# A residual linear layer's base as two slices of seven block products, transposed, beside the slices of the expert layer

### Which function is being tuned?

```python
expert = argmax(cond_8, -1)                       # one expert for each of 128 batches
up   = einsum('bsd,bhd->bsh', x, W_up[expert]) + b_up      # s 128, d 512, h 1024
gate = einsum('bsd,bhd->bsh', x, W_gate[expert]) + b_gate
x = x + einsum('bsh,bdh->bsd', silu(up) * gate, W_down[expert]) + b_down
base = einsum('btc,oc->bto', x, W_base) + b_base           # 512 x 512
h    = einsum('btc,erc->bter', x, As)                      # E 8, R 16: rank 128 in all
lora = einsum('bter,eor,be->bto', h, Bs, cond_8)
out  = x + base + lora * 2.0
```

### Which lines change?

The base of the second layer is computed transposed (outputs by tokens), also by seven block products: two more slices (`None` in `SLICES`) are put behind the slices 3 and 7 of the expert layer. Sums of the blocks of `y` are made per tile, and `lora_a` works on blocks. The split layer is written to DRAM once and each layer slice is fetched from there into the slot of `w_hi` and `w_lo` that is free. The down products are spread over all ten slices. Bias and drains lie partly on ScalarE, and the store of a tile is one step at its end. Cut to the core, in the order constants and shared helpers, SyncE, TensorE, ScalarE, VectorE:

```diff
+L_A11, L_S1, L_A12, L_S2, L_S3, L_S4, L_A22 = (QW * k for k in range(7))
+L_EARLY = 4 * QW
+L_ROW = 7 * QW
+SLICES = (0, 1, 2, 3, None, 4, 5, 6, 7, None)
+LAYER_AT = (4, 9)
+NR = len(SLICES)
...
+DOWN_FROM = (-3, 0, 4, 8, 10, 13, 16, 20, 24, 28, 29)
...
+        def add_y(ops, k):
+            t1, t2, t3, t4 = (by_chunk(x_sum[:, m, :]) for m in range(4))
+            b11, b12, b21, b22 = (y_block(d, h) for d in range(2) for h in range(2))
+            if k == 0:
+                ins = ops.tensor_tensor(t1, b12, b11, ALU.subtract)
+            elif k == 1:
+                ins = ops.tensor_tensor(t3, b12, b22, ALU.subtract)
+            elif k == 2:
+                ins = ops.tensor_tensor(t2, b22, t1, ALU.subtract)
+            else:
+                ins = ops.tensor_tensor(t4, b21, t2, ALU.subtract)
+            ins.then_inc(yt_ok, 1)
...
+            def load_layer(k, m):
+                sp.wait_ge(prod1_ok, NR * k + LAYER_AT[m])
+                sp.wait_ge(l_out, 96)
+                slot = LAYER_AT[m] % RING
+                for part, at in enumerate((slice(0, L_EARLY), slice(L_EARLY, L_ROW))):
+                    sp.dma_start(w_hi[:, slot, at].bitcast(F32), layer[m, 0, :, at]).then_inc(lw_in[part], 16)
+                    sp.dma_start(w_lo[:, slot, at].bitcast(F32), layer[m, 1, :, at]).then_inc(lw_in[part], 16)
...
+                    if j == 3:
+                        load_layer(k, 0)
+                        sp.wait_ge(a_f_ok, k + 1)
+                        sp.wait_ge(table_ok, 1)
+                        load_x(t + 1, ahead)
+                    if j == NJ - 1:
+                        load_layer(k, 1)
                     raw_free(t, j)
...
+            def low_rank(ps, at, t_half):
+                w, x = slice(at, at + P), slice(t_half * HALF, (t_half + 1) * HALF)
+                return product(ps[:, 0:HALF], r_hi[:, w], r_lo[:, w], a_hi[:, x], a_lo[:, x], False, True, True)
...
+                for half, parts in enumerate((((R_A, X_B11), (R_A + QW, X_B21)), ((R_AS, X_B22), (R_A, X_T3)))):
+                    for i, (at, q) in enumerate(parts):
+                        pe.wait_ge(y_ok[q], k + 1)
+                        for c in range(2):
+                            w, x = slice(at + c * P, at + (c + 1) * P), slice(c * HALF, (c + 1) * HALF)
+                            ins = product(o_ps[:, half * HALF:(half + 1) * HALF], r_hi[:, w], r_lo[:, w],
+                                          y_hi[:, q, x], y_lo[:, q, x], i == 0 and c == 0, i == 1 and c == 1, True)
...
+                    if j is None:
...
+                        blocks(chain, i % RING, L_A11, y_hi, y_lo, X_B11, True).then_inc(prod1_ok, 1)
+                        pe.wait_ge(gate2_ok, r)
+                        y_there(X_T1)
+                        blocks(gate_ps, i % RING, L_S1, y_hi, y_lo, X_T1, True)
+                        pe.wait_ge(silu_ok, NJ * t + SLICES[i - 1] + 1)
+                        y_there(X_B21)
+                        blocks(other, i % RING, L_A12, y_hi, y_lo, X_B21, True)
+                        pe.wait_ge(one_ok, r + 1)
+                        y_there(X_T2)
+                        blocks(chain, i % RING, L_S2, y_hi, y_lo, X_T2, False).then_inc(chain6_ok, 1)
+                        pe.wait_ge(a_ok, k + 1)
+                        low_rank(gate_ps, R_B + (m + 2) * P, 1).then_inc(prod5_ok, 1)
+                        low_rank(other, R_B + m * P, 0).then_inc(prod2_ok, 1)
+                        downs(range(lo_n, behind))
+                        pe.wait_ge(half_ok, r + 1)
+                        pe.wait_ge(lw_in[1], 32 * (2 * k + m + 1))
+                        y_there(X_T3)
+                        blocks(chain, i % RING, L_S3, y_hi, y_lo, X_T3, False).then_inc(chain7_ok, 1)
+                        downs(range(behind, hi_n))
+                        pe.wait_ge(five_ok, r + 1)
+                        y_there(X_B22)
+                        blocks(gate_ps, i % RING, L_S4, y_hi, y_lo, X_B22, False)
+                        low_rank(gate_ps, R_BD + m * P, 1).then_inc(lay_gate_ok, 1)
+                        pe.wait_ge(up2_ok, r + 1)
+                        y_there(X_T4)
+                        blocks(chain, i % RING, L_A22, y_hi, y_lo, X_T4, False)
+                        low_rank(chain, R_B + (m + 2) * P, 0).then_inc(lay_ok, 2)
+                        continue
...
+                    if i == 3:
+                        lora_a_blocks(k, first)
+                    downs(range(lo_n, behind))
                     pe.wait_ge(half_ok, r + 1)
...
+                    if after is not None:
+                        weights(t if i < NR - 1 else t + 1, after, W_PLAIN if tail and i == NR - 1 else W_DOWN,
+                                (i + 1) % RING)
...
+                    nc.scalar.activation(half[:, :], chain[:, 0:HALF], ACT.Identity, bias=bias_m).then_inc(half_ok, 1)
+                    if after is not None:
+                        weights_down(after)
+                    if i == 1:
+                        split_y_block(k, X_B11)
+                    if i == 2:
+                        split_y_block(k, X_B21)
+                        split_y_block(k, X_B22)
+                    if i == 3:
+                        split_a(k, G)
                     if j == NJ - 1:
...
+                    if j is None:
+                        if i == NR - 1 and tail:
+                            split_x(t + 1, G, 2)
+                        elif i == NR - 1:
+                            split_block(t + 1, X_T3)
+                            split_block(t + 1, X_B22)
+                            split_block(t + 1, X_T4)
...
+                        act.wait_ge(lay_ok, DC * k + 2 * layer_m + 2)
+                        nc.scalar.activation(o_sb[:, 0:2, layer_m + 2, :], by_batch(chain[:, 0:HALF], 2), ACT.Identity,
+                                             bias=l_bias[:, layer_m + 2:layer_m + 3]).then_inc(o_ok, 2)
+                        continue
...
+                    if j is None:
+                        m = LAYER_AT.index(i)
+                        if i == NR - 1 and not tail:
+                            split_block(t + 1, X_T3)
+                        weights(s_after, after, width, (i + 1) % RING)
+                        if m == 0:
+                            for u in range(G):
+                                dve.wait_ge(stored[u], 16 * k)
+                        dve.wait_ge(five_ok, r + 1)
+                        dve.wait_ge(chain7_ok, r + 1)
+                        nc.vector.tensor_tensor(o_sb[:, 2:4, m + 2, :], by_batch(chain[:, 0:HALF], 2),
+                                                by_batch(five[:, :], 2), ALU.add).then_inc(up2_ok, 1)
+                        dve.wait_ge(one_ok, r + 1)
+                        dve.wait_ge(prod2_ok, r + 1)
+                        nc.vector.tensor_tensor(o_sb[:, 0:2, m, :], by_batch(other[:, 0:HALF], 2),
+                                                by_batch(one[:, :], 2), ALU.add).then_inc(gate1_ok, 1)
+                        weights_down(s_after, after)
+                        dve.wait_ge(half_ok, r + 1)
+                        dve.wait_ge(lay_gate_ok, 2 * k + m + 1)
+                        nc.vector.tensor_tensor(o_sb[:, 2:4, m, :], by_batch(gate_ps[:, 0:HALF], 2),
+                                                by_batch(half[:, :], 2), ALU.add).then_inc(gate2_ok, 1)
+                        if i == NR - 1 and tail:
+                            split_x(t + 1, G, 2)
+                        elif i == NR - 1:
+                            split_block(t + 1, X_B22)
+                            split_block(t + 1, X_T4)
+                        continue
...
+                    if i == 3:
+                        for q in (X_B22, X_T3, X_T1, X_T2, X_T4):
+                            y_low_block(k, q)
                         weigh_a(k, G)
...
-                if tail:
-                    split_hid_halves(t, NJ - 1)
-                    split_x(t + 1, G, X_B22)
-                    drain_output(k, G - 1, o_ps)
-                else:
-                    split_block(t + 1, X_T3)
```

More of the change, by code:

```diff
@@ L97, in constants, with build @@
     return {"con_a": a, "con_b": b}
-def build(nc, xt, we, cond, l1, consts_a, consts_b, sums, out):
+def build(nc, xt, we, cond, l1, consts_a, consts_b, sums, layer, a21, out):
     with ExitStack() as ctx:
@@ L204, in routed @@
                                     max_val=MAXT - 2)
-            second = eng.value_load(table[0:1, T_SECOND:T_SECOND + 1], min_val=MIN_WHOLE - 3, max_val=MAXT - 3)
-            return last, count, before, second
+            return last, count, before
         def slice_landed(t, j):
@@ L212, in run @@
         def run(eng, plan, lead, whole, tile, second_layer):
-            last, count, before, second = plan
+            last, count, before = plan
             lead()
[L218 to L222, removed]
+            whole(0, True, False)
+            with eng.Fori(1, before) as k:
+                whole(k, False, False)
```

(195 more changed lines are left out.)

387 lines of the change are left out of this document (220 added, 167 removed).

### Where does the old version spend its time?

The page is one execution under the profiler, slowest core; times in us unless marked ns, Lnnn a source line. Parts: engine busy times, 40 slices in busy tenths (PEclk is TensorE's granted clock), DMA queues, the critical chain, the costliest instruction groups (busy, mean ns, idle before and its releaser), DMA issues.

```text
span 2628.2 us, 50628 instructions
## 1 busy us (share of the span) xinstructions
PE 2576.6 (98%) x16172; PEld 2333.7 (89%) x16172; DVE 1908.8 (73%) x3013; ACT 1386.8 (53%) x2563; POOL 322.4 (12%) x388
## 2 busy tenths in 40 slices
PE   6999999999999999999999999999999999999998
PEld 4888888888888899999899999899999889999998
DVE  5788788887888777777777777777777764555565
ACT  3555555555555555555555555555555553434453
POOL 3333333333333000000000000000000000000000
PEclk9999999999999999999999999999999999999999
DMA  6666666666666544444444444444444443444464
GB/s 223 202 236 211 233 217 218 216 220 218 223 223 212 169 154 137 153 145 144 145 156 133 157 141 145 147 156 133 158 140 144 146 144 107 129 131 124 141 181 141
DMA packets 219662, 443.66 MB, mean 169 GB/s; under 512 B 60752, under 2 KB 60880, under 8 KB 219472
## 3 DMA queue, kind: packets, MB, share of 16 engines
q1 hardware_dynamic: 201024, 375.51, 43.9%
q0 software_dynamic: 18432, 67.12, 7.3%
q10 hardware_dynamic: 144, 0.28, 0.0%
HBM read 375.70 MB, written 67.11 MB: 168 GB/s over the span
## 4 chain that ended last, share of the span: by engine, by line
PE 90%; DVE 5%; issue 2%; ACT 1%; DMA 1%; SPq 0%; DVEq 0%; ACTq 0%
PE y_ps L460 9%; PE y_ps L461 9%; PE y_ps L462 9%; PE o_ps L460 6%; PE o_ps L461 6%; PE o_ps L462 6%; PE up_ps L461 6%; PE up_ps L460 6%; PE up_ps L462 6%; PE gate_ps L460 5%; PE gate_ps L462 5%; PE gate_ps L461 5%; PE pair_ps L460 4%; PE pair_ps L461 4%; PE pair_ps L462 4%
## 5 line engine op out<-in xcount | busy, mean ns | idle before, releaser
L913 DVE TENSOR_TENSOR w_lo<-w_raw,w_hi 128x1792 fp32r<-128x1792 f32 (+1 forms) x281 | 516.5, 1838 | 145.9 <-ACT w_hi L640 144.7
L758 ACT ACTIVATE silu<-up,w_bias 128x256 f32<-128x256 f32 x208 | 106.1, 510 | 674.9 <-DVE up L1061 674.9
L640 ACT ACTIVATE w_hi<-w_raw 128x1792 fp32r<-128x1792 f32 (+1 forms) x281 | 428.5, 1525 | 34.4 <-DMA w_bias<-we_dram 34.0
L460 PE MATMUL y_ps<-hid_hi,d_hi 128*128 128x512 f32 (+2 forms) x1120 | 420.0, 375 | 5.7 <-DVE hid_lo L913 5.5
L462 PE MATMUL y_ps<-hid_hi,d_lo 128*128 128x512 f32 (+2 forms) x1120 | 420.5, 375 | 0.0
L461 PE MATMUL y_ps<-hid_lo,d_hi 128*128 128x512 f32 (+2 forms) x1120 | 420.0, 375 | 0.0
L460 PE MATMUL up_ps<-x_hi,w_hi 128*128 128x256 f32 (+2 forms) x1328 | 384.2, 289 | 15.8 <-DVE x_lo L913 12.5
L461 PE MATMUL up_ps<-x_lo,w_hi 128*128 128x256 f32 (+2 forms) x1328 | 385.2, 290 | 0.0
L462 PE MATMUL up_ps<-x_hi,w_lo 128*128 128x256 f32 (+2 forms) x1328 | 385.1, 290 | 0.0
L460 PE MATMUL gate_ps<-x_hi,w_hi 128*128 128x256 f32 (+2 forms) x1120 | 330.7, 295 | 4.8 <-DVE gate L1079 4.5
L462 PE MATMUL gate_ps<-x_hi,w_lo 128*128 128x256 f32 (+2 forms) x1120 | 326.1, 291 | 0.0
(11 more groups left out here) (136 smaller groups left out, 5241.3 us busy)
## 6 DMA issues: line engine op xcount, KB each, us to landing
w_raw<-we_dram SPq DMA_DIRECT2D x433, 256.0 KB, 2.8
w_raw<-sums SPq DMA_DIRECT2D x208, 512.0 KB, 3.5
w_raw<-we_dram SPq DMA_DIRECT2D x208, 384.0 KB, 4.4
x_raw<-xt_dram SPq DMA_DIRECT2D x132, 256.5 KB
made<-we_dram POOLq DMA_DIRECT2D x64, 512.0 KB, 3.8
sums<-made POOLq DMA_DIRECT2D x64, 512.0 KB, 3.9
out<-late SPq DMA_DIRECT2D x128, 256.0 KB, 4.5
w_bias<-we_dram SPq DMA_DIRECT2D x283, 3.0 KB, 4.4
```

What stands on the lines that cost most here:

```text
L460: nc.tensor.matmul(ps, left_hi, right_hi, start=start, stop=False, skip_group_check=more)
L640: nc.scalar.activation(out, raw, ACT.Copy).then_inc(done, 1)
L758: nc.scalar.activation(silu[:, j % 2, HALF:N], up2[:, :], ACT.Silu, bias=bias[:, 0:1]).then_inc(silu2_ok, 1)
L913: nc.vector.tensor_tensor(out, raw, hi, ALU.subtract).then_inc(done, 1)
```

### How fast was the old version?

| | before |
|---|---|
| median of 3 runs | 2626.98 us (2625.79 to 2627.84) |
| profiled execution | 2630.05 us, its span 2628.2 us |
| busy: TensorE / its weight loads | 2576.6 us (98%) / 2333.7 us (89%) |
| busy: VectorE, ScalarE, GpSimd | 1908.8 (73%), 1386.8 (53%), 322.4 us (12%) |
| TensorE instructions | 16172 |
| DMA | 443.66 MB, mean 169 GB/s |
| chain that ended last | PE 90%, DVE 5%, issue 2%, ACT 1%, DMA 1% |
| VectorE in 40 slices | 5788788887888777777777777777777764555565 |
| DMA engines in 40 slices | 6666666666666544444444444444444443444464 |

### Faster or slower?

Slower: a run takes 4.8% more time than it did.

The changed kernel takes 2752.99 us (median of 4 runs, 2746.99 to 2760.44) against 2626.39 us: a ratio of 1.0485, interval 1.0457 to 1.0513. It is 127 us slower. The direction was forecast, the size was not: the range ended at 2675 us.

What follows compares the result with a forecast made beforehand. The prediction took TensorE to bound the kernel where the change acts. From 2627 us it took off 31 for columns, added 57 for the new wait and 2 for the rest: 2655 us, range 2635 to 2675.

Steps and rivals of the forecast that it cites:

- The new wait: Last slice of a tile: TensorE waits about 2.3 us for VectorE's split of the next X_T3; 25 tiles, 57 us lost.
- The columns: Second layer on TensorE: 132 matmuls of 256 columns replace 72 of 512, saving 1.2 us a tile, about 31 us.
- The rest is small: Added half-size passes and sums, two more megabyte-sized loads a tile, and splitting the layer in the lead: 2 us together.
- the loads: Two more megabyte-sized loads a tile on the DMA engines, counted within the 2 us for the rest.
- the splitting of the layer in the lead: Lead, ahead of the tiles: splitting the layer costs something too, counted within the 2 us for the rest.
- The strongest way to the other side: Last slice: ScalarE rounds X_T3 early enough to hide the wait; near 2600 us; chance of faster by over 0.2%: 0.10.
- the 2600 us of that sentence: Whole kernel: time it would end near if the X_T3 wait is hidden and only the matmul count shows.

### Why was the prediction right on the cause and wrong on the size?

**The new wait: right, and the main cause.** The prediction said that in a tile's last slice VectorE would split the next tile's X_T3 ahead of its weights, while ScalarE rounds X_T3 only after `half` and the down weights, so that TensorE would wait 2.3 us, 25 times, 57 us in all. The trace has that wait 25 times, and 57.6 us were lost there. With nothing changed but the order on VectorE (the weights first, X_T3 after) the kernel took 2694.05 us instead of 2752.99: 59 us of the 127. Two reductions on VectorE whose result nobody reads, put into the kernel before so that TensorE waited 2.3 us once a tile, made it 77 us slower (2704.6 us). This wait, with the half clock behind it, is the main cause.

**The columns: right in the count, a little too cheap in the price.** 132 matmuls of 256 columns instead of 72 of 512 were to save 1.2 us a tile, 31 us. 26 us of it lie inside the tiles of four at these prices. But the 256-column matmuls of the expert layer, which the change doesn't touch, went from 0.1181 to 0.1195 us each (means over some 8000 distances without a pause, in the tiles of four). It is 0.1195 in all five kernels made from the changed one and stays 0.1181 in the kernel before with a wait, so it comes with the changed work and not with the waits; what in it does this, no run shows. It costs 11 us in all, a third of what the columns were to save. With the X_T3 split late, the store late and the fetch left out, a middle tile takes 78.4 us instead of 78.9.

**The step that failed: "The rest is small", 2 us.** It was about 90 us: four parts that make 77, none of which had a term of its own, and 13 us of small losses.

- *Half clock, 24.1 us.* The sum priced the wait as idle time and nothing else. Behind 15 of the 25 waits, within 1.5 us of their end, TensorE was granted 1.2 instead of 2.4 GHz for 3.41 us, in which matmuls of 256 columns follow at 0.21 instead of 0.12 us. With the wait taken out 7.1 us were left, all behind other waits of over 2 us; with such a wait put into the kernel before, 13.4 us appeared where there had been none. 1.5 of the 24.1 us belong to a stretch from ahead of the first tile, so the 15 cost about 22.6 us, 1.5 us each. The Trainium skill, "TensorE: Matmul & The Clock Gate", section "Terms", puts the penalty of throttled time at about that time times (1 - K/N), one half here; as an estimate, 15 stretches of 3.41 us give 25.6 us by it, 3 us more than the trace has.
- *The fetch of the split layer, 29.5 us ahead of the two layer slices.* The prediction named the loads and gave them no price of their own. A layer slice's 1.8 MB can be fetched only when the slot two slices back is free, at the start of the slice before. Issued at 1358.64 us, they kept the DMA engines at a share of 0.99 and 367 GB/s for the eight microseconds to 1366, and TensorE waited for them until 1365.63. With the fetch left out (the layer slices multiply what lies in the slots) the kernel took 24 us less, and 42 us less where the X_T3 wait was already gone. The Trainium skill, "DMA: Bandwidth & Descriptors", section "Specifications", gives about 358 GB/s as one core's limit to HBM; the trace has 367 GB/s here, and 389 over the last four of the eight microseconds, so it does not agree with that figure as a ceiling.
- *SyncE, 10.7 us in slice 2, ahead of its fifth block product.* The prediction took no account of the queue that issues the loads. The tile's store had moved to the tile's end, ahead of ten table reads of some 7 us; its four issues take about 2.5 us, and behind the reads the slot of the weights was already free, so the weights of slice 3 were issued late. With the X_T3 split late, putting the store behind the next tile's first loads took off 21 us (2694.05 to 2673.18).
- *Start and end, 12.3 us.* The prediction named the splitting of the layer in the lead, within the 2 us. The split layer is written to DRAM in the lead, ahead of the weights of the next slices; ScalarE stood idle for 12.68 us there, and the first tile of four began 7.6 us later; that the write is the reason is read from the trace, no run left it out. The end took 4.7 us more, in part for the layer's reload into plain form (4.3 us of waiting).

Of the 13 us of small losses in the tiles of four about 9 are no waits: they are the 11 us from 0.1181 to 0.1195 us, less some 2 us that come back where a matmul of 512 columns is followed by one of 256 (0.2286 instead of 0.2344 us). The other 4 us are small waits; no run took them apart.

**The strongest way to the other side** was that ScalarE's rounding would come early enough to hide the wait. It came exactly where the order of the instructions puts it. Even with that wait gone, the fetch left out and the store moved too, the kernel took 2639.36 us, 0.4% above the one before; the 2600 us of that sentence were not reached by any of them.

### What carries over to other kernels?

When one engine's order puts a piece of work that waits for a second engine ahead of work that a third is waiting for, add up the chain from the rows: it came out within 1% here. Then price what such a wait sets off: where TensorE has been busy without a gap, 2 us of idle time can be followed by 3.4 us at half clock, which added 21% (13.4 us to 63.8) to 39% (22.6 us to 57.6) to the price of the waits. And a transfer, a store or a register read that is "small" by its share of the span must be placed in time like an instruction: when is its slot free, what is ahead of it in its queue, and when is it needed.

### What did the runs show of the hardware?

- In the tiles of four every 3.41 us half-clock stretch, in the changed kernel, in three made from it and in the kernel before with a wait put in, began in the last 0.5 us of a TensorE wait of 2.0 us or more or within 1.5 us behind it. None of the some 40 waits of 0.4 to 1.3 us and of the five of 1.5 to 1.8 us that the changed kernel has in these tiles had one right behind it. Not every long wait has one: 15 of 25 in the changed kernel, 12 of 25 without the fetch, 9 of 25 in the kernel before with a wait of 2.3 us. No run was made to find what chooses among them.
- Gains did not simply add: the late X_T3 split alone gave 59 us, the missing fetch alone 24, both 101.
- The first matmul behind a wait is followed by the next only after 0.22 us instead of 0.12.
- The same 256-column matmuls follow each other at 0.1181 us in the kernel before and at 0.1195 us in the changed one and all five made from it.
- A pass on SyncE over ten table entries takes about 7 us (up to 8.7 in the first third), most of a slice.
